# Exponentials of an attention split over two engines: 10 to 12 of 117 score groups per unit go to VectorE as a polynomial

## The edit

A step is now two score banks instead of three (`TAKE = 2`), so a unit has 117 groups. Six banks `S` form three slots of two for ScalarE, and the ring of probabilities has seven slots of two. In each unit 10 (first group of heads) or 12 (the others) of the 117 score groups, every ninth, are left to VectorE. PE puts their two heads one after the other into bank `O[:, 1]`, the second two steps after the first; VectorE takes each head out as an integer, and computes 2^x from the exponent bits and a cubic polynomial of the mantissa: two copies from PSUM of 512 columns, two bitwise operations of 1,024 columns and four multiply-adds of 1,024 columns. These are issued up to 14 steps ahead of the unit, and their value matmuls 11 to 19 steps after the scores. All value matmuls accumulate in the single bank `O[:, 0]`; the row sums are spread into `O[:, 1]`, between two polynomial groups. GpSimd scales the rows of the values that meet a polynomial group by the polynomial's leading coefficient. Several small tiles now share one block of SBUF, and their stores are waited for before the attention starts.

```diff
-TAKE = 3
+TAKE = 2
...
-S_BANKS, P_BANKS = 6, 15
-S_SLOTS, P_SLOTS = S_BANKS // TAKE, P_BANKS // TAKE
+S_SLOTS, P_SLOTS, Y_SLOTS = 3, 7, 4
...
-LAG = 2
-SUMS_AT = 7
+POLY_AT = tuple(tuple(range(2, 2 + 9 * n, 9)) for n in (10, 12, 12, 12))
...
+LAG, FIRST_LAG, POLY_LAG, NEXT_LAG, SECOND, SUMS_AT, COPY_AT = 3, 4, 19, 11, 2, 8, 2
+POLY_STEPS = (-14, -6, 2, 19, 27, 35, 43, 51, 59, 67, 75, 83)
...
+            def poly_score(d, i):
+
+                u = UNIT_OF_POLY[d]
+                e = POLY_AT[u // 2][d - POLY_FIRST[u]]
+                if poly0 + d or i:
+                    pe.wait_ge(taken, 2 * (poly0 + d) + i)
...
+                score(u, S_SLOTS * TAKE, e // 2, 2 * (e % 2) + i).then_inc(poly_scores, 1)
...
+            for step in range(STEPS_ALL):
+                if step < LUT_ALL:
+                    scores(step)
+                if step in FIRST_HEAD_AT:
+                    poly_score(FIRST_HEAD_AT[step], 0)
+                if step in SECOND_HEAD_AT:
+                    poly_score(SECOND_HEAD_AT[step], 1)
+                if step in LUT_VALUES_AT:
+                    lut_values(*LUT_VALUES_AT[step])
+                if step in POLY_VALUES_AT:
+                    poly_values(POLY_VALUES_AT[step])
+                if step - SUMS_AT in LUT_FIRST[1:UNITS]:
+                    spread_sums(LUT_FIRST.index(step - SUMS_AT) - 1)
...
             for u in range(UNITS):
-                copy_out(u)
-                invert(u)
-                normalise(u)
+                for i in range(POLY_N[u]):
+                    d = poly0 + POLY_FIRST[u] + i
+                    take(d, 0)
+                    if u and i == COPY_AT:
+                        copy_out(u - 1)
+                    if d > poly0:
+                        horner2(d - 1)
+                    take(d, 1)
+                    if d > poly0:
+                        horner3(d - 1)
+                    fraction(d)
+                    if d > poly0:
+                        scale(d - 1)
+                    power(d)
+                    horner1(d)
+                    if u and i == COPY_AT:
+                        invert(u - 1)
+                        normalise(u - 1)
```

More of the change, by code:

```diff
@@ L42 @@
 ROWS = SHIFT + 3
-TAKE = 3
+TAKE = 2
 BANKS = GH * (NT - 1) + 1
 EXPS = (BANKS + TAKE - 1) // TAKE
-S_BANKS, P_BANKS = 6, 15
-S_SLOTS, P_SLOTS = S_BANKS // TAKE, P_BANKS // TAKE
+S_SLOTS, P_SLOTS, Y_SLOTS = 3, 7, 4
 UNITS = 2 * GROUPS
-LAG = 2
-SUMS_AT = 7
+UNITS_ALL = range(UNITS)
+POLY_AT = tuple(tuple(range(2, 2 + 9 * n, 9)) for n in (10, 12, 12, 12))
+LUT_AT = tuple(tuple(e for e in range(EXPS) if e not in at) for at in POLY_AT)
+POLY_N = [len(POLY_AT[u // 2]) for u in UNITS_ALL]
+LUT_N = [len(LUT_AT[u // 2]) for u in UNITS_ALL]
+LUT_FIRST = [sum(LUT_N[:u]) for u in range(UNITS + 1)]
+POLY_FIRST = [sum(POLY_N[:u]) for u in range(UNITS + 1)]
+LUT_SETS = [(n + 1) // 2 for n in LUT_N]
+SETS_FIRST = [sum(LUT_SETS[:u]) for u in range(UNITS + 1)]
+LUT_ALL, POLY_ALL, SETS_ALL = LUT_FIRST[-1], POLY_FIRST[-1], SETS_FIRST[-1]
+UNIT_OF_LUT = [u for u in UNITS_ALL for _ in range(LUT_N[u])]
+UNIT_OF_POLY = [u for u in UNITS_ALL for _ in range(POLY_N[u])]
+LAG, FIRST_LAG, POLY_LAG, NEXT_LAG, SECOND, SUMS_AT, COPY_AT = 3, 4, 19, 11, 2, 8, 2
+POLY_STEPS = (-14, -6, 2, 19, 27, 35, 43, 51, 59, 67, 75, 83)
+POLY_STEP = [8 * i if u == 0 else LUT_FIRST[u] + POLY_STEPS[i] for u in UNITS_ALL for i in range(POLY_N[u])]
+FIRST_HEAD_AT = {step: d for d, step in enumerate(POLY_STEP)}
+SECOND_HEAD_AT = {step + SECOND: d for d, step in enumerate(POLY_STEP)}
+POLY_VALUES_AT = {max(POLY_STEP[d] + POLY_LAG, POLY_STEP[min(d + 1, POLY_ALL - 1)] + NEXT_LAG): d // 2 for d in range(1, POLY_ALL, 2)}
+LUT_VALUES_AT = {LUT_FIRST[u] + min(2 * k + 1, LUT_N[u] - 1) + (LAG if k else FIRST_LAG): (u, k)
+                 for u in UNITS_ALL for k in range(LUT_SETS[u])}
+STEPS_ALL = max(max(POLY_VALUES_AT), max(LUT_VALUES_AT)) + 1
+LOG2E = 1.4426950408889634
+B0, B1, B2, B3 = 37.67976145513931, 23.053950114241847, 12.310574311297644, -0.15702560426936218
+LEAD = 0.013534167995951817
+FRACTION, ONE, EXPONENT, HALF_RANGE = 0x007FFFFF, 0x3F800000, 0x7F800000, 0x40000000
 SLOT_BLOCKS = TT + EXPERTS - 1
@@ L143, in program, with pair_of @@
         xs = sb("xs", [P, TT, C])
-        xn = sb("xn", [P, TT, C])
-        xT = sb("xT", [P, TOKENS])
-        qsc = xn[:, :, :].rearrange("p t c -> p (t c)")
+        scratch = sb("scratch", [P, 14 * BANK])
+        parts = scratch[:, 0:6 * BANK].bitcast(BF16).rearrange("p (n i k) -> p n i k", n=4, i=3)
+        xn = scratch[:, 6 * BANK:8 * BANK].rearrange("p (t c) -> p t c", t=TT)
+        xT = scratch[:, 8 * BANK:10 * BANK]
+        wq_sb = scratch[:, 10 * BANK:10 * BANK + 3 * C].rearrange("p (i c) -> p i c", i=3)
+        wT = scratch[:, 10 * BANK + 3 * C:10 * BANK + 6 * C]
+        wp_sb = scratch[:, 10 * BANK + 6 * C:10 * BANK + 7 * C]
+        wpT_sb = scratch[:, 10 * BANK + 7 * C:10 * BANK + 8 * C]
+        def pair_of(first):
+            return scratch[:, first * BANK:(first + 2) * BANK].rearrange("p (j q) -> p j q", j=2)
+        spare = work[:, 24 * BANK:26 * BANK].rearrange("p (j q) -> p j q", j=2)
+        ybuf = [pair_of(0), pair_of(2), pair_of(4), spare]
+        wbuf = [pair_of(6), pair_of(8)]
+        hbuf = [pair_of(10), pair_of(12)]
+        qsc = scratch[:, 6 * BANK:8 * BANK]
         rest = sb("rest", [P, 2, BANK])
-        parts = sb("parts", [P, 4, 3, BANK], BF16)
         part_slots = [parts[:, i, :, :] for i in range(4)]
@@ L278, in program @@
         o_zero = sem("o_zero")
+        v_scaled = sem("v_scaled")
+        poly_scores = sem("poly_scores")
+        taken = sem("taken")
+        fraction_done = sem("fraction_done")
+        power_done = sem("power_done")
+        horner = sem("horner")
+        poly_done = sem("poly_done")
+        poly_used = sem("poly_used")
         fb_k = sem("fb_k")
@@ L507, in _ @@
             nc.gpsimd.memset(kst[:, 2:4, :].bitcast(I32), ONES_PAIR).then_inc(consts_done, 1)
+            pool.wait_ge(values_done, CT // STAGE)
+            pool.wait_ge(v_self_out, 2)
+            for g in range(GROUPS):
+                for e in POLY_AT[g]:
+                    h = GH * g + 2 * (e % 2)
+                    rows = vres[:, e // 2, h:h + 2, :].rearrange("p a d -> p (a d)")
+                    nc.gpsimd.tensor_scalar(rows, rows, LEAD / 2, None, ALU.mult).then_inc(v_scaled, 1)
             nc.gpsimd.memset(blank[:, :], 0.0).then_inc(blank_done, 1)
@@ new lines, in attention_pe, with key_wait, score @@
+            lut0, poly0, sets0, unit0 = LUT_ALL * base, POLY_ALL * base, SETS_ALL * base, UNITS * base
+            def key_wait(u, t):
+                if u == 0 and base == 0:
+                    pe.wait_ge(k_stack_in, 16 * K_LOADS if t < K_CUTS[1] // P else stacks_in(0))
+                else:
+                    pe.wait_ge(k_stack_in, stacks_in(2 * GROUPS * base + u // 2))
+            def score(u, bank, t, j):
+                g, half, r = u // 2, u % 2, slice(64 * (j % 2), 64 * (j % 2) + ROWS)
+                return nc.tensor.matmul(S[:, bank, :] if bank < S_SLOTS * TAKE else O[:, 1, :],
+                                        kst[r, 2 * (g % 2) + j // 2, t * P:(t + 1) * P],
+                                        qst[r, 2 * g + j // 2, half * HALF:(half + 1) * HALF], start=True, stop=True)
@@ new lines, in scores @@
+            def scores(step):
+                u = UNIT_OF_LUT[step]
+                k, e = step - LUT_FIRST[u], LUT_AT[u // 2][step - LUT_FIRST[u]]
+                bank = TAKE * ((lut0 + step) % S_SLOTS)
+                if lut0 + step >= S_SLOTS:
+                    pe.wait_ge(exp_done, lut0 + step - S_SLOTS + 1)
+                if k == 0 or (u == 0 and e // 2 >= K_CUTS[1] // P > LUT_AT[0][k - 1] // 2):
+                    key_wait(u, e // 2)
+                if e < EXPS - 1:
+                    for i in range(TAKE):
+                        last = score(u, bank + i, e // 2, 2 * (e % 2) + i)
+                else:
+                    g, half = u // 2, u % 2
+                    for j in range(GH):
+                        r = slice(64 * (j % 2), 64 * (j % 2) + ROWS)
+                        last = nc.tensor.matmul(S[32 * j:32 * j + 32, bank, :],
+                                                kst[r, 2 * (g % 2) + j // 2, (NT - 1) * P:(NT - 1) * P + 32],
+                                                qst[r, 2 * g + j // 2, half * HALF:(half + 1) * HALF], start=True, stop=True,
+                                                tile_position=(64 * (j % 2), 32 * j))
+                last.then_inc(scores_ready, 1)
@@ new lines, in poly_score @@
+            def poly_score(d, i):
[3 more added lines that the diff above has]
+                    pe.wait_ge(taken, 2 * (poly0 + d) + i)
+                if i == 0:
+                    before = [v for v in UNITS_ALL if LUT_FIRST[v + 1] + SUMS_AT < POLY_STEP[d]]
+                    if unit0 + len(before):
```

(104 more changed lines are left out.)

84 lines of the change are left out of this document (16 added, 68 removed).

## The computation

```python
k = jnp.concatenate([extra_k, k], axis=2)      # 16 heads of width 8
v = jnp.concatenate([extra_v, v], axis=2)
attn = jnp.einsum('bhnd,bhmd->bhnm', q * scale, k).astype(jnp.float32)
attn = jax.nn.softmax(attn, axis=-1).astype(dtype)
out = jnp.einsum('bhnm,bhmd->bhnd', attn, v)
out = out.transpose(0, 2, 1, 3).reshape(B, N, C)
...
x = x + jnp.tanh(g_xattn[0]) * _L0_xattn_ref(_layernorm(x, axis=-1), ctx_2048, ...)
x = x + jnp.tanh(g_ffn[0]) * _L0_ffn_ref(_layernorm(x, axis=-1), ...)
```

## Baseline

| what | us |
|---|---|
| median of the timed runs | 1036.98 |
| lowest and highest of three | 1036.98, 1038.79 |
| the profiled execution's own time | 1037.22 |
| span of the profiled execution | 1035.4 |
| PE busy in the span | 907.7 |
| ACT busy in the span | 895.7 |
| DVE busy in the span | 123.1 |
| from 540 to 660 us: PE, ACT, DVE busy | 114.45, 118.82, 5.34 |
| granted PE clock from 540 to 660 us | 1.00 of full |

### Profiler output for the unedited kernel

One profiled execution on the slowest core, in us unless ns is written; L12 is line 12 of the kernel. 1 busy time (PEld: TensorE's weight loads), 2 busy tenths in 40 slices (PEclk: granted clock), 3 DMA queues, 4 the chain that ended last, 5 costly groups with the idle time before them and its releaser, 6 DMA issues.

```text
span 1035.4 us, 14533 instructions
## 1 busy us (share of the span) xinstructions
PE 907.7 (88%) x6195; PEld 202.6 (20%) x6195; DVE 123.1 (12%) x224; ACT 895.7 (87%) x745; POOL 70.5 (7%) x70
## 2 busy tenths in 40 slices
PE   2517999999999999999999999999999999997857
PEld 2302111111111111111111111111111111113547
DVE  5541000010001000100020002000200020002525
ACT  2734999999999999999999999999999999993123
POOL 4650000000000000000000000000000000000135
PEclk8657999999999999999999999999999999998589
DMA  6853550000015200000053000000000000001530
GB/s 185 267 195 77 115 73 8 1 1 1 1 23 63 29 1 1 1 1 1 11 65 39 1 1 1 1 1 1 1 1 1 1 1 1 1 1 38 159 113 16
DMA packets 35495, 38.79 MB, mean 37 GB/s; under 512 B 2838, under 2 KB 32057, under 8 KB 34656
## 3 DMA queue, kind: packets, MB, share of 16 engines
q1 hardware_dynamic: 34560, 36.21, 15.7%
q0 software_dynamic: 864, 1.59, 0.5%
HBM read 27.47 MB, written 10.77 MB: 37 GB/s over the span
## 4 chain that ended last, share of the span: by engine, by line
ACT 61%; issue 19%; PE 12%; DVE 3%; DMA 3%; POOL 2%; POOLq 0%; SPq 0%; ACTq 0%; DVEq 0%
ACT work L800 60%; PE O L600 3%; PE S L574 2%; PE S L767 2%; DMA k_parts<-parts 2%; PE S L776 1%; PE O L616 1%; DVE xn L896 1%; PE O L639 1%; POOL slot_rows L540 1%; POOL parts L502 1%; DVE work L977 1%; DMA qst<-bound_rows 0%; ACT parts L835 0%; DVE rest L915 0%
## 5 line engine op out<-in xcount | busy, mean ns | idle before, releaser
L800 ACT ACTIVATE work<-S 128x1536 f32<-128x1536 f32 x624 | 839.9, 1452 | 30.8 <-PE S L574 29.8
L600 PE MATMUL O<-work,vres 128*9 128x512 f32 x3712 | 486.9, 597 | 0.2 <-ACT work L800 0.2
L574 PE MATMUL S<-qst,kst 51*128 51x512 bf16 x1856 | 372.7, 384 | 42.2 <-ACT work L800 39.4
L574 PEld LDWEIGHTS S<-qst,kst 51*128 51x128 bf16 x1856 | 68.7, 93 | 516.4 <-ACT work L800 501.9
L910 DVE COPY work<-O 128x512 f32<-128x512 f32 x8 | 5.5, 692 | 765.7 <-PE O L600 765.7
L600 PEld LDWEIGHTS O<-work,vres 128*9 128x9 f32 x3712 | 55.0, 88 | 197.0 <-issue 192.9
L525 POOL PARTITION_ALL_REDUCE lall<-lneg x1 | 0.4, 380 | 871.3 <-DVE lneg L985 871.3
L876 ACT ACTIVATE kst<-S,b_now 128x128 f32<-128x128 f32 x60 | 17.2, 369 | 36.3 <-PE S L767 36.3
L915 DVE RECIPROCAL rest<-O 128x512 f32<-128x512 f32 x8 | 26.8, 3347 | 0.0
L544 POOL DMA_INDIRECT out_dram<-vres x15 | 19.7, 1311 | 23.5 <-DVE vres L1114 17.8
L502 POOL TENSOR_TENSOR parts<-rest,parts 128x512 bf16<-128x512 f32 (+1 forms) x17 | 19.3, 1141 | 24.7 <-ACT parts L835 24.5
(11 more groups left out here) (140 smaller groups left out, 255.7 us busy)
## 6 DMA issues: line engine op xcount, KB each, us to landing
kst<-k_parts SPq DMA_DIRECT2D x36, 236.0 KB
work<-in_ctx_dram SPq DMA_DIRECT2D x10, 640.0 KB, 6.7
k_parts<-parts SPq DMA_DIRECT2D x14, 384.0 KB, 5.5
kst<-in_L_ffn_w_dram SPq DMA_DIRECT2D x16, 256.0 KB, 4.7
slot_rows<-blank SPq DMA_DIRECT2D x15, 129.0 KB, 3.7
vres<-slot_rows SPq DMA_DIRECT2D x5, 387.0 KB, 6.2
kst<-k_parts SPq DMA_DIRECT2D x12, 140.0 KB
qst<-q_parts SPq DMA_DIRECT2D x12, 128.0 KB
```

The lines of the kernel that those rows point to most:

```text
L574: last = nc.tensor.matmul(S[:, bank, :], kst[r, 2 * (g % 2) + j // 2, t * P:(t + 1) * P], qst[r, 2 * g + j // 2, half * HALF:(half + 1) * ...
L600: last = nc.tensor.matmul(O[32 * j:32 * j + D + 1, half, :], v, probs[:, b % P_BANKS, :], start=(t == 0), stop=(t == NT - 1), tile_positio ...
L800: nc.scalar.activation(probs[:, p0:p0 + count, :], S[:, s0:s0 + count, :], ACT.Exp).then_inc(exp_done, 1)
```

## Forecast, written ahead of the run

VectorE was to bound six units at 100 us and ScalarE two at 98: 800 us for the attention, less some 5 for overlap or lag. Saving 45 to 50 us, so 988 us, range 965 to 1016.

## Measured

New time over old: 0.9328, so faster.

| kernel | median, us | runs | ratio to before, 95% interval |
|---|---|---|---|
| before | 1036.98 | 4 (1035.87 to 1038.79) | |
| changed | 967.61 | 4 (965.83 to 968.63) | 0.9328, 0.9307 to 0.9348 |

The change takes 69.4 us off, 6.7%. It lies in the attention: the first exponential starts at 89.2 us before and at 88.8 us now, and from the start of the last one to the end of the span it is 96.5 us before (1035.4 - 938.9) and 96.2 us now (966.4 - 870.2).

A forecast was written before the change was run, and what follows sets the result against it.

The forecast's parts named there:

- ScalarE's price: Attention: a two-bank exponential every 0.92 us instead of 1.346; 773 us in all, 67 less than 840.
- the step that failed: Attention: VectorE, at 100 us a unit, sets the pace in six units through PE's in-order waits.
- The group: VectorE's work per score group: copies 1.38, bitwise operations 1.40, multiply-adds 5.12, together 7.9 us.
- the overlap: Attention: VectorE operations overlapping a little, or VectorE lagging across units, takes some 5 us off 800.
- The base: Attention before the change: 840 us, with an exponential every 1.346 us.
- PE, right in outcome: Attention: PE should just fit; 802 us of the 840, some 50 less for pairs, some 20 back for single scores.
- the other two terms: PE in the attention: 802 us scaled from busy 114.45 of 120 us, and some 50 us less for pairs.
- The wait ahead of the attention: Before the attention: a longer wait, costing a few us.
- its way to be slower: VectorE's bitwise operations at one element per cycle: group 9 us, unit 113 us, kernel about 1070 us; slower 0.09.

## Review

### Why the gain was 69 us, and where the prediction erred

**The main cause.** ScalarE set the pace of the attention before the change and still does. Taking 92 of 936 score groups from it is worth 79 us (1046.4 us with no group on VectorE, 1005.0 with six a unit, 967.6 with ten or twelve), and the smaller instructions and the new order that make this possible cost 10 us (1046.4 against 1037.0 before). With ScalarE's exponentials cut to half their columns and the work of PE and VectorE left as it is, the changed kernel fell to 924.8 us, which it couldn't have if PE or VectorE had been the limit.

**The time came near the low end of the stated range, 965 to 1016 us,** and not by the path that was forecast: the forecast had VectorE setting the pace. Its direction and ScalarE's price were right; what follows takes the steps one by one.

**ScalarE, right.** The forecast was 0.92 us per exponential, 96.6 us for a unit of 105; the trace has 97.0 us. The distance of two starts is 0.903 us at 1,024 columns and 1.331 us at 1,536, so 0.84 us per 1,000 columns and some 0.05 us fixed; the rest are stalls. The Trainium skill, Perfetto Trace Analysis, section Optimizing Scalar/DVE Operations, states a fixed access cost of about 51 ns for a ScalarE operation on PSUM, apart from the longer latency that a profile shows. The two measured distances bear that out: with 0.836 ns a column they leave 47 ns.

**VectorE, the step that failed.** The prediction let VectorE set the pace in six units, at 100 us each, through PE's in-order waits. It sets none: a unit takes 97.0 us, and in the trace VectorE waits 0.14 to 0.53 us for PE ahead of its groups. Two things were mis-sized. The group was put at 7.9 us from durations, with a multiply-add at 1.28 us; its operations last 2 x 0.69 + 2 x 0.69 + 4 x 1.22 = 7.6 us. And they take only 6.9 us, as each starts 0.08 to 0.09 us before the one ahead has ended. The prediction had named the overlap and given it 5 us over the whole kernel, lag across units included; it is worth 12 x 0.7 = 8 us in every unit. A third term wasn't in the sum and works the other way: once a unit VectorE stands still for 3.35 us, because PE's program has no group for it for 17 steps, in which it has one group and 5.3 us of unit work to do. VectorE would need 12 x 6.94 + 5.3 + 3.35 = 92 us a unit.

So about 5 us a unit separate VectorE from the limit, and the forecast was close in kind. With one 0.60 us operation more per group, for which adding up durations gave 1016 us, the kernel took 976.0 us, and there VectorE is the limit, by 12 groups of 7.54 us, 5.3 us of unit work and a hole of 2.65 us. With ScalarE's exponentials cut to half their columns VectorE is the limit too, at 92.3 us a unit, with PE nearly level.

That the overlap needs neighbours which don't depend on each other was shown by reordering: four dependent neighbours in eight made the group 7.44 us and the unit 97.9 us. The Trainium skill, in the same section, says that the write-acknowledgement half of an operation's latency overlaps with the next instruction. With its figure of about 60 ns fixed for VectorE on SBUF, and 1.04 ns a column from two multiply-adds of the kernel before (0.352 us at 128 columns, 0.751 at 512), a multiply-add of 1,024 columns would take an estimated 1.13 us. The trace agrees: an independent neighbour starts 1.13 us behind it.

**The base, mis-sized.** The prediction took 840 us, the busy time of the exponentials, for the attention before, and 1.346 us, the busy time of one, for their distance. From the first start to the last it is 1.364 us a start (849.7 us in 623), and eight units of 106.1 us are 849: the stalls at each boundary belong to it. The stated 988 us is a saving of 49 us: six units of 100 and two of 98 us are 796 (the prediction rounds them to 800), less 5 for overlap and lag 791. This was 9 us short through the base and 11 short through VectorE (780 us measured); together that is the 20 us missing.

**PE, right in outcome.** It was said to just fit, at 772 us for the attention: 802 us scaled from its busy 114.45 of 120 us, less 50 us because scores come in pairs and no longer in threes, plus 20 us for the single scores of VectorE's groups. But 92.3 us a unit, at which it ran where ScalarE was narrowed, is 738 us, and it can't need more. Pairs do help: before, three scores took 0.53 us until the first value matmul (500.97 to 501.50 in the trace), and now four take 0.53 us where PE is behind (548.22 to 548.75). Single scores cost 0.22 us each, some 40 us in all, 20 more than forecast. So the other two terms (the scaling gives 801 us and not 802, a slip of no weight) came out at least 54 us too dear together; how that splits between them wasn't measured.

**The wait ahead of the attention** was to cost a few us and cost nothing: the first exponential starts at 88.8 us, at 89.2 before. What the prediction named as its way to be slower, bitwise operations at the rate of the multiply-adds, didn't come: they take 0.69 us for 1,024 columns, as forecast, and a multiply-add 1.22.

### What to carry to other kernels

Price a chain of instructions on VectorE or ScalarE by the distance of their starts and not by their durations, and put operations that don't need each other side by side. A PE that is 98% busy and fills the chain of waits may still have slack: cut the suspected engine's work in half and see who stops the kernel next, and read that from who waits for whom, not from the busy shares (PE was 99.8% busy there, and VectorE, at 96%, was the one that didn't wait). When work moves to an idle engine, count the holes as well, here 3.35 us a unit in which the program gives VectorE nothing to do, since they eat its slack before its busy share shows it. Here the hole isn't a wait for the bank that scores and row sums share, though it stands next to it: the bank was free 3.7 us before the next score came. Whether a group placed a few steps earlier would give VectorE that slack back wasn't tried.

### What was unexpected of the hardware

On VectorE an operation of 0.69 us is followed by an independent one after 0.60 us and by a dependent one after 0.72 us; a multiply-add of 1.22 us after 1.13 and 1.26 us. The Trainium skill, VectorE: DVE Perf Modes, section The DRAIN you can't avoid, tells of copies whose total was the same with a semaphore after each as with one at the end. Here a wait on the operation just ahead costs 0.12 us, so for this case the measurement decides. A copy of 512 columns from PSUM and a bitwise operation of 1,024 columns in SBUF have the same distance, 0.60 us.
